# Residual through the projection's banks: x is copied in by ScalarE, two bias matmuls become GpSimd additions, and the order of all engines' work is new

## The diff under test

Seven parts: (1) residual_1 on VectorE is gone; ScalarE copies x into the bank of bbank, and the projection's matmuls accumulate on it (start=False); statistics and norm of the first layer norm read the bank instead of SBUF. (2) The projection's bias is no matmul any more; GpSimd adds bproj to x in place, after x was transposed for the projections. (3) The down layer's bias is no matmul either; GpSimd adds b_pr to x1 after its rounding. Both biases are loaded as rows spread over the 128 partitions. (4) relu and exp of a feature map are issued apart on ScalarE, as are maximum, power and factor, or statistics, aggregate and mean, on VectorE, and rstd and shift on GpSimd; other work stands between them. (5) The order of all five queues is new; loops over steps are written out. (6) The spreading transposes of the reciprocals are written as one accumulation group of a bank. (7) Waits that another wait already implies are left out.

```diff
-            def residual_1(n, b, g):
-                nc.vector.tensor_tensor(r1[:, 2 * g:2 * g + 2].rearrange("p t c -> p (t c)"), bbank[1 - g][:, :],
-                                        x_sb[:, b, 2 * g:2 * g + 2].rearrange("p t c -> p (t c)"), ALU.add).then_inc(s_r1, 1)
-        r1 = sb("r1", [P, TILES, C])
+        r1 = [bbank[1 - t // 2][:, (t % 2) * C:(t % 2 + 1) * C] for t in range(TILES)]
+            def x_to_bank(n, g):      # ScalarE
+                nc.scalar.copy(bbank[1 - g][:, :], x_sb[:, n % 2, 2 * g:2 * g + 2].rearrange("p t c -> p (t c)")).then_inc(s_seed, 1)
+            def add_bproj(n):         # GpSimd
+                nc.gpsimd.tensor_tensor(x_sb[:, n % 2], x_sb[:, n % 2], bproj_rows[:, :].unsqueeze(1).broadcast_to([P, TILES, C]),
+                                        ALU.add).then_inc(s_xb, 1)
+            def add_b_pr(n):          # GpSimd
+                nc.gpsimd.tensor_tensor(x1[:, n % 2], x1[:, n % 2], b_pr_rows[:, :].unsqueeze(1).broadcast_to([P, TILES, C]),
+                                        ALU.add).then_inc(s_x1b, 1)
             def project_out(n, g):
-                    nc.tensor.matmul(dst, ones_k[:, :], bias_rows[:, HID:HID + C], start=True, stop=False)
                     for c in range(CC):
-                        last = nc.tensor.matmul(dst, y[:, c, t * P:(t + 1) * P], WprojT[:, c], start=False, stop=(c == CC - 1))
+                        last = nc.tensor.matmul(dst, y[:, c, t * P:(t + 1) * P], WprojT[:, c], start=False, stop=(c == CC - 1), skip_group_check=True)
             def down(n, t):
-                nc.tensor.matmul(down_ps, ones_k[:, :], bias_rows[:, HID + C:], start=True, stop=False)
-                    last = nc.tensor.matmul(down_ps, hT[:, slot, c], w_prT[:, c], start=False, stop=(c == HC - 1))
+                    last = nc.tensor.matmul(down_ps, hT[:, slot, c], w_prT[:, c], start=(c == 0), stop=(c == HC - 1))
+            # GpSimd, a stretch of the new order
+            q_times_kvsum(4, 1)
+            rstd_2(ALL)
+            round_h(3, 0)
+            round_h(3, 1)
+            shift_2(ALL)
+            round_h(3, 2)
+            round_h(3, 3)
+            rstd_1(ALL)
+            shift_1(ALL)
+            q_times_ksum(5, 0)
+            round_x(4, ALL)
+            q_times_ksum(5, 1)
+            add_b_pr(4)
+            q_times_kvsum(5, 0)
+            add_bproj(5)
+            q_times_kvsum(5, 1)
+            # VectorE, a stretch of the new order
+            h_max(3, 1)
+            attention_out(4, 1)
+            h_power(3, 1)
+            h_factor(3, 1)
+            h_max(3, 2)
+            h_power(3, 2)
+            quantise_h(3, 0)
+            h_factor(3, 2)
+            h_max(3, 3)
```

More of the change, by code:

```diff
@@ L318, in _ @@
-            for s in range(STEPS):
-                step(s)
+            sp.wait_ge(s_xq, 2)
+            turn_xq(1)
+            sp.wait_ge(s_hq, 5)
+            turn_hq(1, 0)
+            sp.wait_ge(s_hq, 6)
+            turn_hq(1, 1)
+            sp.wait_ge(s_seed, 6)
+            load(4)
+            sp.wait_ge(s_o, 1)
+            store(0)
+            sp.wait_ge(s_hq, 7)
+            turn_hq(1, 2)
+            sp.wait_ge(s_xq, 3)
+            turn_xq(2)
+            sp.wait_ge(s_hq, 8)
+            turn_hq(1, 3)
@@ new lines, in _ @@
+            sp.wait_ge(s_hq, 9)
+            turn_hq(2, 0)
+            sp.wait_ge(s_hq, 10)
+            turn_hq(2, 1)
+            sp.wait_ge(s_hq, 11)
+            turn_hq(2, 2)
+            load(5)
+            store(1)
+            sp.wait_ge(s_hq, 12)
+            turn_hq(2, 3)
+            sp.wait_ge(s_xq, 4)
+            turn_xq(3)
+            sp.wait_ge(s_hq, 13)
+            turn_hq(3, 0)
+            sp.wait_ge(s_seed, 10)
+            load(6)
+            sp.wait_ge(s_hq, 14)
+            turn_hq(3, 1)
@@ L321, in _ @@
+            sp.wait_ge(s_hq, 15)
+            turn_hq(3, 2)
+            store(2)
+            sp.wait_ge(s_hq, 16)
+            turn_hq(3, 3)
+            sp.wait_ge(s_xq, 5)
+            turn_xq(4)
+            sp.wait_ge(s_hq, 17)
+            turn_hq(4, 0)
+            sp.wait_ge(s_hq, 18)
+            turn_hq(4, 1)
+            load(7)
+            sp.wait_ge(s_hq, 19)
+            turn_hq(4, 2)
+            sp.wait_ge(s_xq, 6)
             turn_xq(5)
+            store(3)
+            sp.wait_ge(s_hq, 20)
@@ L422, in _ @@
             round_h(0, 2)
+            pool.wait_ge(s_ve1, 2)
+            rstd_1(ALL)
+            pool.wait_ge(s_rs1, 2)
+            shift_1(ALL)
             round_h(0, 3)
[L424 to L454, removed]
+            pool.wait_ge(s_ksum, 5)
+            q_times_ksum(2, 0)
+            pool.wait_ge(s_xinv, 2)
+            round_x(1, ALL)
+            pool.wait_ge(s_ksum, 6)
+            q_times_ksum(2, 1)
+            q_times_kvsum(2, 0)
+            pool.wait_ge(s_kvsum, 6)
@@ new lines, in _ @@
+            q_times_kvsum(2, 1)
+            add_bproj(2)
+            pool.wait_ge(s_ve2, 1)
+            rstd_2(ALL)
+            pool.wait_ge(s_hinv, 5)
+            round_h(1, 0)
+            pool.wait_ge(s_hinv, 6)
+            round_h(1, 1)
+            pool.wait_ge(s_rs2, 1)
+            shift_2(ALL)
+            add_b_pr(1)
+            pool.wait_ge(s_hinv, 7)
+            round_h(1, 2)
+            pool.wait_ge(s_ve1, 3)
+            rstd_1(ALL)
+            pool.wait_ge(s_rs1, 3)
+            shift_1(ALL)
@@ new lines, in _ @@
+            pool.wait_ge(s_f[0], 7)
+            q_times_ksum(3, 0)
+            pool.wait_ge(s_xinv, 3)
+            round_x(2, ALL)
+            pool.wait_ge(s_f[0], 8)
+            q_times_ksum(3, 1)
+            pool.wait_ge(s_hinv, 8)
+            round_h(1, 3)
+            pool.wait_ge(s_kvsum, 7)
+            q_times_kvsum(3, 0)
+            add_b_pr(2)
+            pool.wait_ge(s_kvsum, 8)
+            q_times_kvsum(3, 1)
+            add_bproj(3)
+            pool.wait_ge(s_hinv, 9)
+            round_h(2, 0)
@@ new lines, in _ @@
+            pool.wait_ge(s_hinv, 10)
+            round_h(2, 1)
+            pool.wait_ge(s_ve2, 2)
+            rstd_2(ALL)
+            pool.wait_ge(s_rs2, 2)
+            shift_2(ALL)
+            pool.wait_ge(s_hinv, 11)
+            round_h(2, 2)
+            pool.wait_ge(s_ve1, 4)
+            rstd_1(ALL)
+            pool.wait_ge(s_rs1, 4)
+            shift_1(ALL)
+            pool.wait_ge(s_hinv, 12)
+            round_h(2, 3)
+            add_bproj(4)
+            pool.wait_ge(s_xinv, 4)
@@ new lines, in _ @@
+            pool.wait_ge(s_kvsum, 11)
+            q_times_kvsum(5, 0)
+            add_bproj(5)
+            pool.wait_ge(s_kvsum, 12)
+            q_times_kvsum(5, 1)
+            pool.wait_ge(s_ve2, 4)
+            rstd_2(ALL)
+            pool.wait_ge(s_rs2, 4)
+            shift_2(ALL)
+            pool.wait_ge(s_hinv, 17)
+            round_h(4, 0)
+            pool.wait_ge(s_hinv, 18)
+            round_h(4, 1)
+            pool.wait_ge(s_hinv, 19)
+            round_h(4, 2)
+            pool.wait_ge(s_ve1, 6)
@@ new lines, in _ @@
+            rstd_1(ALL)
+            pool.wait_ge(s_rs1, 6)
+            shift_1(ALL)
+            pool.wait_ge(s_hinv, 20)
+            round_h(4, 3)
+            pool.wait_ge(s_xinv, 6)
+            round_x(5, ALL)
+            q_times_ksum(6, 0)
+            pool.wait_ge(s_f[0], 14)
+            q_times_ksum(6, 1)
+            pool.wait_ge(s_kvsum, 13)
+            q_times_kvsum(6, 0)
+            add_b_pr(5)
+            pool.wait_ge(s_kvsum, 14)
+            q_times_kvsum(6, 1)
+            add_bproj(6)
@@ L654, in _ @@
-            for s in range(STEPS):
-                step(s)
+            act.wait_ge(s_h_ps, 5)
+            gelu(0, 2, 0)
+            act.wait_ge(s_h_ps, 6)
+            gelu(0, 2, 1)
+            act.wait_ge(s_y, 3)
+            x_to_bank(1, 0)
+            act.wait_ge(s_y, 4)
+            x_to_bank(1, 1)
+            act.wait_ge(s_h_ps, 7)
+            gelu(0, 3, 0)
+            act.wait_ge(s_h_ps, 8)
+            gelu(0, 3, 1)
+            relu_negative(2, 1, 0, abank[0])
+            act.wait_ge(s_relu[1], 5)
@@ L987, in _ @@
-            for s in range(STEPS):
-                step(s)
-            residual_2(4, 0, 0)
+            dve.wait_ge(s_hamax, 3)
+            h_power(0, 2)
+            dve.wait_ge(s_h, 8)
+            h_max(0, 3)
+            dve.wait_ge(s_hexp, 3)
+            h_factor(0, 2)
+            dve.wait_ge(s_hamax, 4)
+            h_power(0, 3)
+            dve.wait_ge(s_hexp, 4)
+            h_factor(0, 3)
+            dve.wait_ge(s_proj, 4)
+            stats_1(ALL)
+            dve.wait_ge(s_st1, 2)
@@ new lines, in _ @@
+            clip_den(2)
+            dve.wait_ge(s_den, 3)
+            reciprocal(2)
+            aggregate_2(ALL)
+            dve.wait_ge(s_mv2, 1)
+            mean_var_2(ALL)
+            dve.wait_ge(s_h, 10)
+            h_max(1, 0)
+            dve.wait_ge(s_hamax, 5)
+            h_power(1, 0)
+            dve.wait_ge(s_h, 12)
+            h_max(1, 1)
```

(257 more changed lines are left out.)

1956 lines of the change are left out of this document (1334 added, 622 removed).

## The computation

```python
qkv = einsum('btc,ec->bte', x, Wqkv) + bqkv            # 256 -> 768
q, k = elu(q * scale) + 1, elu(k * scale) + 1
num = q * cumsum(k * v)                                # along the tokens
denom = clip(sum over a head of q * cumsum(k), 1e-3)
x1 = layernorm(x + einsum('btc,ec->bte', num / denom, Wproj) + bproj)
# block_quant: scale = 2^(floor(log2(max |v| of 32)) - 3); round(v / scale) * scale
h  = gelu(block_quant(x1) @ block_quant(w_fc).T + b_fc)             # 256 -> 1024
out = layernorm(x1 + block_quant(h) @ block_quant(w_proj).T + b_proj)
```

## The kernel as it stood

| what | value |
| --- | --- |
| time, median of 3 | 276.22 us (276.06 to 279.74) |
| span of the profiled execution | 273.3 us |
| busy: TensorE | 240.0 us (88%) |
| busy: VectorE | 238.9 us (87%) |
| busy: GpSimd | 155.0 us (57%) |
| busy: ScalarE | 151.0 us (55%) |
| mean granted TensorE clock | 0.982 |
| chain that ended last, by engine | VectorE 56%, TensorE 25%, DMA 8%, GpSimd 4%, issue 3%, ScalarE 2% |

### Its profile

The page is one execution under the profiler, slowest core; times in us unless marked ns, Lnnn a source line. Parts: engine busy times, 40 slices in busy tenths (PEclk is TensorE's granted clock), DMA queues, the critical chain, the costliest instruction groups (busy, mean ns, idle before and its releaser), DMA issues.

```text
span 273.3 us, 3668 instructions
## 1 busy us (share of the span) xinstructions
PE 240.0 (88%) x1204; PEld 143.4 (52%) x1204; DVE 238.9 (87%) x513; ACT 151.0 (55%) x246; POOL 155.0 (57%) x118
## 2 busy tenths in 40 slices
PE   7999889997999899989999899989999989838761
PEld 7546636653566446644656356644664455524340
DVE  1398997998998999899989999899989997978962
ACT  2663277745556851855475754685285646332823
POOL 1076466575376656476566737675647656655851
PEclk9999999999999999999999999999999997979997
DMA  6940020036202473227304490238224530642022
GB/s 155 365 97 2 0 78 1 2 70 155 46 0 38 77 193 42 38 39 190 81 0 77 114 160 0 41 64 205 38 36 44 110 83 0 65 90 78 0 79 77
DMA packets 49474, 20.70 MB, mean 76 GB/s; under 512 B 38960, under 2 KB 49200, under 8 KB 49456
## 3 DMA queue, kind: packets, MB, share of 16 engines
q1 hardware_dynamic: 47824, 20.20, 32.7%
q10 hardware_dynamic: 1632, 0.27, 0.6%
HBM read 7.35 MB, written 4.19 MB: 42 GB/s over the span
## 4 chain that ended last, share of the span: by engine, by line
DVE 56%; PE 25%; DMA 8%; POOL 4%; issue 3%; ACT 2%; SPq 1%; ACTq 0%; POOLq 0%; DVEq 0%
DVE vbank L857 12%; PE abank L1116 8%; DVE hq L758 7%; DVE vbank L821 6%; PE dbank L1193 5%; DVE kvsum L799 4%; DMA h<-in_L_ffn_w_fc_dram 4%; POOL h_round L380 3%; PE hbank L1184 3%; DVE r L815 3%; DVE r L869 3%; DVE vbank L834 3%; DMA xqT<-xq 2%; DVE h_pow L750 2%; DVE kf L782 2%
## 5 line engine op out<-in xcount | busy, mean ns | idle before, releaser
L1116 PE MATMUL abank<-xT,WqkvT 128*128 128x512 f32 x176 | 81.6, 599 | 3.6 <-DVE kf L782 2.2
L380 POOL TENSOR_TENSOR h_round<-h,h_inv 128x1024 f16<-128x1024 f32 x32 | 66.5, 2079 | 31.2 <-DVE h_inv L753 28.5
L527 ACT ACTIVATE h<-hbank 128x512 f32<-128x512 f32 x64 | 36.7, 595 | 51.3 <-PE hbank L1184 51.0
L1116 PEld LDWEIGHTS abank<-xT,WqkvT 128*128 128x128 f32 x176 | 31.1, 190 | 36.2 <-issue 23.7
L857 DVE TENSOR_REDUCE vbank<-h 128x32 f32<-128x1024 f32 x32 | 39.1, 1221 | 1.6 <-ACT h L527 1.5
L349 POOL TENSOR_TENSOR qk<-qf,ksum 128x512 f32<-128x512 f32 x16 | 23.5, 1469 | 29.4 <-DVE ksum L794 18.6
L1184 PE MATMUL hbank<-w_fcT,xqT 128*128 128x512 bf16 x128 | 39.1, 387 | 0.0
L521 ACT ACTIVATE expz<-abank,zbias_neg 128x512 f32<-128x512 f32 x30 | 20.6, 687 | 31.9 <-PE abank L1116 31.4
L1193 PE MATMUL dbank<-w_prT,hT 128*128 128x256 bf16 x256 | 34.4, 279 | 1.9 <-DMA hT<-hq 1.3
L1148 PE MATMUL bbank<-WprojT,y 128*128 128x256 f32 x128 | 32.0, 380 | 0.0
L1193 PEld LDWEIGHTS dbank<-w_prT,hT 128*128 128x128 bf16 x256 | 25.2, 100 | 9.5 <-issue 3.3
(11 more groups left out here) (102 smaller groups left out, 357.4 us busy)
## 6 DMA issues: line engine op xcount, KB each, us to landing
x_sb<-in_L_attn_x_dram SPq DMA_DIRECT2D x8, 512.0 KB, 3.9
out_dram<-o_sb SPq DMA_DIRECT2D x7, 512.0 KB, 3.5
h<-in_L_ffn_w_fc_dram SPq DMA_DIRECT2D x1, 1024.0 KB, 9.6
h<-in_L_ffn_w_proj_dram SPq DMA_DIRECT2D x1, 1024.0 KB, 11.1
Wqkv_sb<-in_L_attn_Wqkv_dram SPq DMA_DIRECT2D x3, 256.0 KB, 6.3
out_dram<-o_sb SPq DMA_DIRECT2D x4, 128.0 KB, 1.7
hT<-hq SPq DMA_TRANSPOSE x28, 3.1
Wproj_sb<-in_L_attn_Wproj_dram ACTq DMA_DIRECT2D x1, 256.0 KB, 7.2
```

Source lines behind the costliest of these rows:

```text
L380: nc.gpsimd.tensor_tensor(h_round[:, t % 2].rearrange("p (g j) -> p g j", j=BLOCK_K), h[:, t].rearrange("p (g j) -> p g j", j=BLOCK_K), h_ ...
L527: nc.scalar.activation(h[:, t, half * HALF:(half + 1) * HALF], hbank[half][:, :], ACT.Gelu).then_inc(s_h, 1)
L1116: last = nc.tensor.matmul(ps[:, :], WqkvT[:, k, e * P:(e + 1) * P], xT[:, k], start=(k == 0), stop=(k == CC - 1))
```

## Timing with the edit

Change in run time: +4.8%.

The changed kernel takes 292.04 us in the median of 4 runs (288.33 to 294.51), beside 276.73 us (276.06 to 279.74) before. The ratio is 1.048, with a 95% interval of 1.039 to 1.056: 4.8% slower, about 13 us.

The account below looks back on a forecast made before the run. VectorE and TensorE were taken to share the bound, with VectorE staying it. From 276.2 us, 10.9 for residual additions and 3 for the order went, 1 for GpSimd's delays came back: 263.3, predicted as 263.5 us, range 256 to 271.

Parts of the forecast that it names:

- The failed step: GpSimd's bias additions just ahead of round_h delay it by up to 2.9 us each; 1 us in all comes back.
- The size of the additions: GpSimd adds a bias to 1,024 elements 16 times, estimated at 2.9 us each, 47 us in all.
- the sum: Whole kernel: 276.2 - 10.9 - 3 + 1 = 263.3 us.
- 10.9 from VectorE's additions: On VectorE the 16 residual additions of x, 684 ns each, go; VectorE stays the bound, so 10.9 us are saved.
- 3 from the order: Power, factor and maximum taken apart hide small gaps between dependent VectorE steps; residual-2 waits may shrink; 3 us gained.
- TensorE was to be relieved by more, 17.8 us: On TensorE the bias matmuls into the projection's and the down bank go, 8.7 and 9.1 us, 17.8 together.
- the duration of ScalarE's copies: ScalarE copies 16 half-chunks into the banks at about 590 ns each, 9.4 us, inside its slack.
- The way to the other side: GpSimd at about 80% of the span becomes a second limit, delaying rounding and norms; time stays about 275 us.
- Its other part: x held in the banks until the norm holds back the next denominators, in the case that stays at about 275 us.

## Review

### Why the prediction was wrong

It forecast 263.5 us and a gain; the kernel takes 13 us more than before (ratio 1.048, 1.039 to 1.056).

**Main cause: the 16 additions on GpSimd, about 10 us.** The failed step is the one that let them give back 1 us, as a delay of the rounding behind them. With the additions cut from 1,024 to 4 columns and nothing else changed the kernel took 280.7 us, and its ratio to the kernel before fell from 1.048 to 1.011. The same cut took 8 us from VectorE's busy time (252.1 to 244.2), in which VectorE had stood still: an instruction that multiplies two SBUF tensors, or makes a small factor from one 16-bit tensor, did not proceed while a GpSimd instruction that had begun first was running (2.89 us for a product that takes 0.67 alone, beside an addition of 2.35 us). That most of the 10 us came through these stalls is read from the trace; the cut also shortened GpSimd's own queue, and no run separates the two. GpSimd was 65% busy and had time, but its time is not free for VectorE. The size of the additions was forecast well: 2.46 us each where 2.9 were estimated, 39.3 us in all where 47 were. What was left out is that they take from the engine that sets the end. The price also hangs on the order: with the same data flow in the order of before, the same cut was worth 1.3% (ratio 1.035 to 1.022), under 4 us.

**Second: two loads that no step of the sum had, about 3.5 us.** Spreading each bias over 128 partitions loads 128 KB each at the start, beside the weights of the feed-forward layer. The first of these weights, w_fc (1 MB), landed 2.6 us later, GpSimd's products came later, TensorE waited 2.8 us for them and ran at a mean granted clock of 0.61 between 22 and 30 us. With the loads put behind w_fc the kernel's ratio fell from 1.048 to 1.035, and with the additions cut in both from 1.011 to 1.001; the intervals of each pair meet, but both pairs say the same. With both costs taken out the kernel took 1.001 (0.996 to 1.006) of the time before, so the two together are as large as the loss.

**The forecast gain of 13.9 us, 10.9 from VectorE's additions and 3 from the order, did not come either.**
- VectorE's 10.9 us were taken away, but in the changed order it stands still for 25 us beside GpSimd's rounding and products even with the additions cut, where it was 1 us before. The new order did close gaps (with both costs out VectorE is idle for 30.7 us where it was 34.4 before), but it also puts a factor that is issued apart from its maximum beside a GpSimd instruction, for whose end it waits (517 ns in the mean, 209 before). No run took these stalls alone away, so their price in time is read from the trace. Nor are they the only reason: with the same data flow in the order of before, the additions cut and stalls of 1.0 us, the kernel still took 1.022 (1.015 to 1.029) of the time before. There its steady steps were 0.2 to 0.5 us shorter where VectorE had 1.4 us less to do, and it waited 0.70 us a step for a gelu that stood behind ScalarE's copies.
- The sum took VectorE's whole 10.9 us because TensorE was to be relieved by more, 17.8 us. That was mis-sized. The duration of a bias matmul was 273 to 283 ns, but in most cases the next matmul began 0.11 us after it: in a pipeline the 64 matmuls occupy by this estimate about 7 us, not 17.8. With 64 such matmuls put back the fastest run was the same, 288.3 us.

**What held:** the duration of ScalarE's copies (591 ns, 9.4 us in all, forecast so). **The way to the other side** named GpSimd as a second limit whose additions delay rounding and norms by 1.5 us a chunk, with 275 us. It had the right engine and nearly the size (10 us in 8 chunks), but not the stalls of VectorE nor the loads. Its other part, that x held in the banks holds back the next denominators, does not show: in the changed kernel they waited for GpSimd's products (3.7 us) and never for the norm.

The trace of the kernel before had the warning, on the other engine. There 26 GpSimd instructions were lengthened, by 10.4 us in all, each beside a product of VectorE that had begun 0.08 to 0.22 us earlier: 15 roundings of h took 2.2 to 2.4 us where the others took 1.90, six products of q 1.65 us in place of 1.27, and two 2.18 and 2.16 us. One of the roundings and one of the two products (timeline of the kernel before, VectorE, then GpSimd):

```profile
87.44 0.69 DVE L758 TENSOR_TENSOR hq<-h_round,h_pow 128x1024 bf16<-128x1024 f16 x1
```

```profile
87.61 2.28 POOL L380 TENSOR_TENSOR h_round<-h,h_inv 128x1024 f16<-128x1024 f32 x1 [0.30 <-DVE h_inv L753]
```

```profile
37.39 1.22 DVE L758 TENSOR_TENSOR hq<-h_round,w_pow 128x2048 bf16<-128x2048 f16 x1
```

```profile
37.55 2.18 POOL L349 TENSOR_TENSOR qk<-qf,ksum 128x512 f32<-128x512 f32 x1 [0.53 <-DVE qf L782]
```

The excess of the last, 0.91 us, is about the rest of VectorE's instruction, 1.06 us. VectorE's own 32 products of h all took 677 to 694 ns. So the two engines met before as well, but the order nearly always let VectorE begin first (it was held 4 times, 1.0 us), and GpSimd, which had time, did the waiting. In the changed kernel 32 of VectorE's products and small factors began second and were held, 33 us in all (GpSimd was still held for 8 us), and the engine that sets the end waited.

### What to carry to other kernels

Before work is moved to GpSimd, list which VectorE instructions have two SBUF inputs or are small 16-bit scalings, and count the new GpSimd time as time taken from them wherever the two can meet and GpSimd begins first; a free share of GpSimd's span says nothing. Where they must meet, let the engine that sets the end begin first. Price a removed matmul by the distance to the next one's start, not by its duration. And count a constant's load at the start as work on the critical path when it runs beside the load of a tensor that an engine already waits for.

### What the runs showed of the hardware

- Which engine is held goes by which began first: in the kernel before, GpSimd was held 26 times beside a VectorE product that had begun up to 0.22 us earlier (10.4 us in all), in the changed kernel VectorE 33 times beside a GpSimd instruction that had begun earlier (33.1 us). A held product ended 0.55 us after GpSimd's instruction, a held factor under 0.06 us after it.
- Two loads of 128 KB, each one row of 1 KB spread over 128 partitions, slowed the other loads while they ran: the data rate was 117 to 234 GB/s between 8.5 and 11 us, where it was 350 GB/s with them issued later, and 1 MB on another queue took 12.3 us from issue to landing in place of 9.6.
- Not every GpSimd instruction holds VectorE for its whole duration. Beside the power on 4 columns, which takes 1.02 us and had begun 0.5 us earlier, a product of VectorE ran in 0.68 us (timeline of the changed kernel, GpSimd, then VectorE):

```profile
71.39 1.02 POOL L396 TENSOR_TENSOR rstd<-vareps,minus_half 128x4 f32<-128x4 f32 x1 [2.16 <-DVE vareps L1255]
```

```profile
71.89 0.68 DVE L1186 TENSOR_TENSOR hq<-h_round,h_pow 128x1024 bf16<-128x1024 f16 x1
```

- TensorE's granted clock fell in a single wait of 2.8 us in the start of the changed kernel, and its mean was 0.61 from 22 to 30 us. With the bias loads issued later the wait was 0.51 us and the clock stayed at 1.00, but with the additions cut as well it was 0.79 in the same stretch, with the same wait. The Trainium skill says in "TensorE: Matmul & The Clock Gate", section "What's actually happening", that the array is gated to half rate by default and activity releases it; the first two of these traces agree, and the third shows that the wait for GpSimd alone does not decide it.
